# Mixture-of-experts tile loop: second-layer weights and bias read at a register address instead of from a staged copy

## The diff under test

The ScalarE copy of W2 and b2, its buffers and its semaphore go. In `output` TensorE reads the tile's expert number into a register and gives the four matmuls a moving operand in `wall` at an address from it. In `copy_y` VectorE does the same for b2. ScalarE no longer waits for the weights before it turns its share of the sorted rows, and TensorE waits for the weights and for `experts` once, ahead of the first tile.

```diff
--- before.py
+++ after.py
@@ -74,7 +74,6 @@
     O_B1, O_W2, O_B2 = W1W, W1W + B1W, W1W + B1W + W2W
     WW = O_B2 + D
     ST1 = W1W + B1W
-    ST2 = W2W + D
 
     def q_tiles(kt):
         return max(0, kt - 1), min(QT, kt + 2)
@@ -167,16 +166,13 @@
         shift2 = mv[:, :, 0]
         mhalf = sb("mhalf", [P, NT])
 
-        pool_ws = sb("pool_ws", [P, 2 * ST1 + 2 * ST2 + 2 * F])
+        pool_ws = sb("pool_ws", [P, max(2 * ST1 + 2 * F, NS * ROW)])
         zs = pool_ws[:, 0:NS * ROW].rearrange("p (j r) -> p j r", r=ROW)
         o = 0
-        stage1, stage2, hid = [], [], []
+        stage1, hid = [], []
         for par in range(2):
             stage1.append(pool_ws[:, o:o + ST1])
             o += ST1
-        for par in range(2):
-            stage2.append(pool_ws[:, o:o + ST2])
-            o += ST2
         for par in range(2):
             hid.append(pool_ws[:, o:o + F])
             o += F
@@ -273,7 +269,6 @@
         zT_act = sem("zT_act")
         gain_made = sem("gain_made")
         w1_staged = sem("w1_staged")
-        w2_staged = sem("w2_staged")
         dest_staged = sem("dest_staged")
         sending = sem("sending")
         h_full = sem("h_full")
@@ -555,15 +550,19 @@
                                           start=True, stop=True)
                 mm.then_inc(h_full, 1)
 
+            def expert_of(j):
+                return pe.value_load(expert[0:1, bass.ds(j, 1)], min_val=0, max_val=E - 1)
+
             def output(j, par):
-                pe.wait_ge(w2_staged, j + 1)
+                e = expert_of(j)
                 pe.wait_ge(h_dve, j + 1)
                 pe.wait_ge(h_act, j + 1)
                 if not isinstance(j, int) or j >= 2:
                     pe.wait_ge(y_copied, j - 1)
                 for c in range(FC):
                     mm = nc.tensor.matmul(ps[:, 4 + par, 0:P], hid[par][:, P * c:P * (c + 1)],
-                                          stage2[par][:, P * c:P * (c + 1)], start=(c == 0), stop=(c == FC - 1))
+                                          wall_flat[:, bass.ds(e * WW + O_W2 + D * c, D)],
+                                          start=(c == 0), stop=(c == FC - 1))
                 mm.then_inc(y_full, 1)
 
             def feed_forward():
@@ -576,6 +575,8 @@
                     mm.then_inc(z_turned, 1)
                 for t in range(FFN_AT - LAG, FFN_AT):
                     weighted(t)
+                pe.wait_ge(experts_done, 1)
+                pe.wait_ge(w_in, 16 * (E + 1))
                 hidden(0, 0)
                 hidden(1, 1)
                 pe.wait_ge(zT_dve, TURNS // 2)
@@ -787,13 +788,14 @@
                 last.then_inc(h_dve, 1)
 
             def copy_y(j, par):
+                e = expert_of(j)
                 dve.wait_ge(y_full, j + 1)
                 if not isinstance(j, int):
                     dve.wait_ge(y_sent[par], 8 * (j - par))
                 elif j >= 2:
                     dve.wait_ge(y_sent[par], 16 * (j // 2))
-                nc.vector.tensor_tensor(ysb[:, par, :], ps[:, 4 + par, 0:P], stage2[par][:, W2W:W2W + D],
-                                        ALU.add).then_inc(y_copied, 1)
+                nc.vector.tensor_tensor(ysb[:, par, :], ps[:, 4 + par, 0:P],
+                                        wall_flat[:, bass.ds(e * WW + O_B2, D)], ALU.add).then_inc(y_copied, 1)
 
             def slot_tile(j, par, before):
                 e = expert_of(j + 2)
@@ -971,26 +973,12 @@
                                                 ACT.Relu, bias=stage1[par][:, F + cc:F + cc + 1])
                 last.then_inc(h_act, 1)
 
-            def expert_of(j):
-                return act.value_load(expert[0:1, bass.ds(j, 1)], min_val=0, max_val=E - 1)
-
-            def stage_2(e, par):
-                nc.scalar.activation(stage2[par], wall_flat[:, bass.ds(e * WW + O_W2, ST2)], ACT.Copy
-                                     ).then_inc(w2_staged, 1)
-
             def turned_rows(n):
                 act.wait_ge(z_turned, n + 1)
                 for c in range(4 * n, min(4 * n + 4, NS)):
                     last = nc.scalar.activation(zT[:, P * c:P * (c + 1)], ps[:, n, P * (c % 4):P * (c % 4) + P],
                                                 ACT.Identity, scale=tile_gain[:, c:c + 1], bias=tile_bias[:, c:c + 1])
                 last.then_inc(zT_act, 1)
-
-            def slot_tile(j, par):
-                e = expert_of(j + 1)
-                relu_half(j, par)
-                if not isinstance(j, int) or j >= 1:
-                    act.wait_ge(y_copied, j)
-                stage_2(e, 1 - par)
 
             act.wait_ge(qk0_full, 1)
             high_part(0, 0, bank(4))
@@ -1012,21 +1000,15 @@
                     task("max_t", 0)
             for t in range(END + 1):
                 if t == FFN_AT:
-                    act.wait_ge(experts_done, 1)
-                    e = [expert_of(j) for j in range(2)]
                     act.wait_ge(gain_made, 2)
+                    act.wait_ge(zs_in, 16)
                     turned_rows(1)
-                    act.wait_ge(z_turned, TURNS)
-                    act.wait_ge(dest_copied, 1)
-                    act.wait_ge(w_in, 16 * (E + 1))
-                    stage_2(e[0], 0)
                     turned_rows(3)
                     relu_half(0, 0)
-                    stage_2(e[1], 1)
                     turned_rows(5)
                     with act.Fori(0, (NS - 1) // 2) as i:
-                        slot_tile(2 * i + 1, 1)
-                        slot_tile(2 * i + 2, 0)
+                        relu_half(2 * i + 1, 1)
+                        relu_half(2 * i + 2, 0)
                 u, kt = divmod(t, QT)
                 if t >= 1:
                     for kind, arg in tasks_at(t - 1):
```

## What the kernel has to compute

```python
xn = _layernorm(x)                                  # x: 4 x 512 tokens, 128 features
s = attention(xn)                                   # 16 heads of 8, window of 128
# feed forward, one of E = 8 experts for each token, F = 512
es = argmax(xn @ centroids.T)
alpha = sigmoid(the winning affinity)
h = relu(_layernorm(xn, ln_g[e], ln_b[e]) @ w1[e].T + b1[e])
ye = xn + h @ w2[e].T + b2[e]                       # rows with es == e
f = alpha * ye + (1.0 - alpha) * xn
return x + s * silu(f)
```

## Baseline

| | |
|---|---|
| median of 3 runs | 280.03 us |
| lowest to highest | 279.74 to 284.65 us |
| span of the profiled execution | 283.7 us |
| busy: PE / DVE / ACT / POOL | 240.1 / 205.1 / 167.6 / 148.0 us |
| chain of waits, largest shares | PE 47%, DVE 17%, issue 13%, DMA 8% |
| ACT copies `pool_ws<-wall`, 24 of them | 17.7 us, 737 ns each |

### One profiled run, no edit

How to read it: one execution, slowest core, us unless ns; L and a number is a source line. 1 busy time by engine, 2 the same in 40 slices (tenths; PEclk the granted TensorE clock), 3 DMA queues, 4 the chain that set the end, 5 groups by cost and what they waited for, 6 DMA issues and landing times.

```text
span 283.7 us, 5396 instructions
## 1 busy us (share of the span) xinstructions
PE 240.1 (85%) x1621; PEld 169.4 (60%) x1621; DVE 205.1 (72%) x493; ACT 167.6 (59%) x431; POOL 148.0 (52%) x204
## 2 busy tenths in 40 slices
PE   0375889996999998999498999979996999899973
PEld 0245456464656574666498899965673766475532
DVE  5989498998677775574465666667786679978781
ACT  1041666574666875674465666657773586587940
POOL 8663952442658776333034656563640763966530
PEclk9995978998589999799689999999997599999995
DMA  6038329177143149275200010101553210100511
GB/s 181 15 61 102 60 70 148 41 156 134 45 124 106 40 113 233 69 197 164 78 12 28 28 37 28 37 28 47 161 94 37 68 29 0 42 1 5 149 37 37
DMA packets 22613, 21.56 MB, mean 76 GB/s; under 512 B 2448, under 2 KB 17936, under 8 KB 22592
## 3 DMA queue, kind: packets, MB, share of 16 engines
q1 hardware_dynamic: 21104, 17.95, 27.6%
q0 software_dynamic: 1488, 3.35, 4.9%
HBM read 9.74 MB, written 5.13 MB: 52 GB/s over the span
## 4 chain that ended last, share of the span: by engine, by line
PE 47%; DVE 17%; issue 13%; DMA 8%; SPq 4%; POOL 4%; ACT 4%; POOLq 1%; DVEq 0%; ACTq 0%
PE ps L487 13%; PE ps L468 11%; PE ps L498 11%; DVE mneg L677 6%; DVE xn L659 4%; DMA f_dram<-ysb,dest 3%; SPq L364 3%; DMA kst<-khl 3%; DMA wall<-in_w_ffn_dram 2%; PE ps L444 2%; PE ps L531 2%; PE ps L540 2%; ACT probs L924 2%; POOL f_dram L1090 1%; PE ps L451 1%
## 5 line engine op out<-in xcount | busy, mean ns | idle before, releaser
L924 ACT ACTIVATE probs<-ps 128x256 f32<-128x256 f32 (+1 forms) x256 | 100.8, 443 | 53.3 <-PE ps L487 51.3
L677 DVE TENSOR_REDUCE mneg<-ps 128x1 f32<-128x384 f32 (+1 forms) x192 | 103.6, 594 | 32.6 <-PE ps L468 31.1
L487 PE MATMUL ps<-qst,kst 97*128 97x256 f32 (+1 forms) x256 | 93.0, 377 | 1.8 <-DVE ysb L795 1.4
L468 PE MATMUL ps<-kst,qst 96*128 96x256 f32 (+1 forms) x256 | 75.8, 352 | 7.8 <-issue 4.0
L487 PEld LDWEIGHTS ps<-qst,kst 97*128 97x128 f32 x256 | 51.0, 203 | 39.1 <-ACT probs L924 22.1
L468 PEld LDWEIGHTS ps<-kst,qst 96*128 96x128 f32 x256 | 49.5, 208 | 16.6 <-issue 8.4
L1072 POOL TENSOR_SCALAR_AFFINE_SELECT probs<-probs 128x512 f32<-128x512 f32 x48 | 30.5, 636 | 55.0 <-ACT probs L924 54.7
L498 PE MATMUL ps<-probs,vp 128*32 128x256 f32 (+1 forms) x512 | 50.1, 468 | 0.6 <-ACT oT L933 0.3
L1078 POOL TENSOR_SCALAR_AFFINE_SELECT probs<-probs 128x512 f32<-128x512 f32 x48 | 30.8, 642 | 19.8 <-ACT probs L924 19.7
L1090 POOL DMA_INDIRECT f_dram<-ysb,dest x23 | 22.7, 987 | 32.5 <-POOL dest L1086 18.0
L553 PE MATMUL ps<-zT,pool_ws 128*128 (+1 forms) x184 | 26.7, 293 | 5.3 <-DVE pool_ws L780 5.3
(11 more groups left out here) (120 smaller groups left out, 241.1 us busy)
## 6 DMA issues: line engine op xcount, KB each, us to landing
wall<-in_w_ffn_dram SPq DMA_DIRECT2D x8, 514.0 KB, 4.5
qst<-qhl SPq DMA_DIRECT2D x96, 32.0 KB
kst<-khl SPq DMA_DIRECT2D x9, 256.0 KB, 5.8
xn<-in_x_dram SPq DMA_DIRECT2D x8, 256.0 KB, 3.2
z_dram<-pool_ws SPq DMA_DIRECT2D x1, 1483.5 KB, 10.9
pool_ws<-z_dram SPq DMA_DIRECT2D x1, 1483.5 KB, 8.9
zrow<-f_dram SPq DMA_DIRECT2D x4, 256.0 KB, 3.9
kst<-khl POOLq DMA_DIRECT2D x3, 256.0 KB, 6.6
```

The costliest lines, as they stand in the source:

```text
L468: mm = nc.tensor.matmul(ps[:, SM + n % RINGS, w * i:w * (i + 1)], qst[0:96, r, j, P * qt:P * (qt + 1)], kst[0:96, b % 2, g, P * lo:P * hi] ...
L487: nc.tensor.matmul(ps[:, st_bank(n), 0:P * (hi - lo)], kst[0:97, b % 2, g, P * kt:P * (kt + 1)], qst[0:97, u % QRING, j, P * lo:P * hi], s ...
L677: nc.vector.tensor_reduce(dst, src, AX.X, ALU.max, negate=True).then_inc(s_max, 1)
L924: nc.scalar.activation(probs[:, t % RING, j, 0:P * (hi - lo)], ps[:, st_bank(n), 0:P * (hi - lo)], ACT.Exp, scale=SCALE).then_inc(exp_done, 1)
```

## A guess before measuring

The prediction took TensorE and GpSimd's chain to bound the tile loop at about 2.05 us a tile. From 280.0 us it added 6.9 for TensorE's load and took off 0.5 at the edges: 286.4, predicted as 286.5 us, range 280.0 to 296.0.

## Timing with the edit

Change in run time: +2.3%.

The kernel with the change took 287.22 us in the median of 4 runs (285.53 to 287.66), the kernel before 280.6 us beside it. The ratio is 1.0227, with a 95% interval of 1.017 to 1.0284. So the change makes the kernel slower, by 0.7 to 2.8 per cent if both intervals are taken together. Ratios are taken over undisturbed executions alone (in the second comparison 5 of 6 of the changed kernel and 4 of 11 of the kernel before), so they can differ from the quotient of two medians.

What follows compares the result with a forecast made beforehand.

Steps and rivals of the forecast that it cites:

- ScalarE's 17.7 us of copies shorten nothing but the edges: Tile loop: removing 24 staging copies of 737 ns from ScalarE, not a bound, saves at most 0.5 us at the edges.
- The loop before was held by TensorE and GpSimd together at about 2.05 us a tile: Tile loop: TensorE, busy 33.67 of 35 us, and GpSimd's scatter chain, 2.06 us between scatters, together set the pace.
- TensorE's load leaves 0.3 us unhidden in each tile, 6.9 us in all: Ahead of each tile's four matmuls: queued work hides part of the load and arithmetic; 0.3 us shows, 23 times.
- VectorE's second load hides in its wait for the scatter, and TensorE is slower anyway: VectorE in the loop: 0.54 us idle hides the load in one tile of two; in the other TensorE is slower.
- The sum: Whole kernel: 280.0 + 6.9 - 0.5 = 286.4 us; chance 0.58 of being slower by over 2%.

Runs made afterwards that it cites:

- the second comparison: The changed kernel, unedited, measured again beside the kernel before in more rounds: ratio 1.0158 (1.0067 to 1.0249), two tiles 4.34 us.

## Review

### Why the predicted number held and its mechanism did not

The main cause of the loss is the second register load of the expert number that VectorE does in each tile, to find b2. With this load alone (W2 still staged, TensorE without a load) two tiles of the loop took 4.35 us, with the whole change 4.34 us, in the kernel before 4.06 us. With a third such load they took 5.61 us. Over the 20 tiles that the steady loop goes through that is 10 x 0.28 = 2.8 us. The prediction put this load at nothing and reached its number by another load, on TensorE, that costs next to nothing in the loop.

- **ScalarE's 17.7 us of copies shorten nothing but the edges: right, with the edges sized too low.** With both new loads taken out and the copies gone the loop still took 4.06 us for two tiles, and the stage, from the first copy of W1 to attention's return, fell from 52.4 to 51.0 us. Forecast were at most 0.5 us there, it was 1.4.
- **The loop before was held by TensorE and GpSimd together at about 2.05 us a tile: right for GpSimd, wrong for TensorE.** 2.03 us were measured. GpSimd's chain (0.97 us of scatter, 0.19 to 0.27 us of copy, 0.82 us from the copy to the next scatter) was without a gap in the kernel before, with TensorE's load alone and without loads, and all three ran at the same pace within 0.02 us a tile. No run shortened GpSimd's chain, so its hold on the pace is supported and not isolated. TensorE did not hold it: at full clock, ahead of the steady loop, it did a tile in 1.79 us (first layer at 146.38, the next tile's at 148.17). Its 33.67 busy us of 35 were read as having no room, but it had about a quarter of a microsecond in each tile.
- **TensorE's load leaves 0.3 us unhidden in each tile, 6.9 us in all: wrong.** This is the term that made the forecast. TensorE reading W2 in place, with its load, and b2 still staged, kept the loop at 4.06 to 4.10 us, against 4.06 to 4.07: 0 to 0.03 us for two tiles where 0.6 were forecast. In that run's first tiles at full clock a tile took 1.79 us, as without the load, so load (303 ns) and arithmetic (151 ns) were hidden whole there. In the steady loop VectorE did begin to wait for TensorE, so not all of the load need be hidden in it, but the pace lost no more than these 0.03 us. The 0.3 us rested on no row: the 0.20 us of idle TensorE that it leaned on stands at the turn of the loop in a kernel where TensorE loads no expert number. The load shows ahead of the first output, where nothing is queued: 1.33 us of idle TensorE against 0.27 us before. The stage went from 52.4 to 53.6 us, so the term measures about 1.2 us, once, and not 6.9. That is one profile, and the clock is in it: TensorE stayed at the low clock (0.50) for about 9.8 us of the stage, in the kernel before for 6 to 6.6 us.
- **VectorE's second load hides in its wait for the scatter, and TensorE is slower anyway: wrong.** Its relu and addition stood 0.58 us apart in one tile and 1.15 us in the other, of which 0.54 us were waiting. With the load they stand 1.06 and 0.97 us apart: one tile gets 0.48 us longer, and the other, which had the wait to give, only 0.18 us shorter. VectorE had 23.3 us of work in 35, which looked like room. But it also idles while its sequencer does register work: the profile writes that time as "issue", and it was there before, 0.33 and 0.48 us ahead of each relu. A further load on VectorE lengthened the "issue" ahead of the addition by 0.63 to 0.64 us.
- **The sum.** Forecast were 6.4 us more. In the profiles the stage grew by 3.0 us (52.4 and 52.3 us before, 55.6 and 55.2 us after), near the sum of its parts, 2.8 us for VectorE's load and 1.2 us for TensorE's less 1.4 us for the copies. The measured ratios were 1.0227 (1.017 to 1.0284) and, in more runs, 1.0158 (1.0067 to 1.0249), of 280.6 us 6.4 and 4.4 us. The parts add up only roughly, since each is one profile and TensorE's run had lost most of ScalarE's copy too. So the predicted 286.5 us met the first median of 287.2 us by luck: its one large term, TensorE's 6.9 us, was wrong and happened to have the size of the whole, and the load that costs most stood at nothing.
- **What stays open.** The 1.4 to 3.4 us between the stage and the ratios. Outside the stage the two kernels do the same work, and the same stretch of attention took 8.9 us in one execution of the changed kernel and 11.5 us in another, at granted clocks of 1.00 and 0.74. Identical code gave a ratio of 0.9905 with an interval that leaves out 1. In the longer comparison the medians of all executions lie only 1.65 us apart (286.35 and 284.70 us), less than the stage's own 3.0. Both profiles of the changed kernel reached the stage later (139.5 us) than the two of the kernel before (138.3 and 135.6 us), but the kernel with VectorE's load alone, which is the kernel before up to that point, reached it at 141.6 us. One execution differs from the next there by more than the change could be seen by, so a loss outside the stage is not shown.

The chain of waits of the changed kernel names the scatter's DMA with 9% of the span, and 49.7% in nine microseconds of the loop. That reading leads astray here: a third load on VectorE slowed the loop at once. The chain names the landing, at 161.82 us, of the scatter started at 159.59, but the program waits there only for the scatter two tiles before, and that through GpSimd's copy of the offsets, which had run at 160.55. VectorE's addition ended at 161.16 and the scatter began at 161.94, 0.78 us later. With the third load, where the profile names the addition itself, the distance was the same (162.29 to 163.08 us). So the addition came last.

### What to carry to other kernels

Replacing a copy by a read at a register address moves work from a data path into sequencers. Count the loads of each engine's sequencer, find what that engine has queued while it does them, and take "issue" in the idle column as time in use: an engine that is busy for two thirds can be full. Here TensorE, with eight matmul records queued, hid such a load; VectorE, whose operations take 0.3 to 0.6 us with a wait or register work between them, paid 0.28 us for two of them while it still had a wait of 0.54 us to give, and 0.635 us for each one after that. A busy share of 96% (33.67 of 35 us) is no proof that an engine sets the pace either: look for a stretch where nothing holds it, and read how fast it goes there.

### What the runs showed of the hardware

- A register load of one number costs VectorE more than its record. The records are 308 ns for the load, 190 ns for the arithmetic and 23 ns for the assert, 0.52 us together; one more of them made each tile 0.635 us longer. The Trainium skill, in "DMA: Bandwidth & Descriptors", section "Latency and other measured facts", gives about 600 ns as the floor of a `tensor_load`. The added time of 0.635 us for the load with its arithmetic and assert is near that; the record of the load alone (308 ns) is not.
- A register load on TensorE cost nothing that shows where matmuls were queued (1.79 us a tile at full clock with it and without), and about 1.1 us where none were (0.05 us from the end of what it waited for to the first matmul without it, 1.12 us with it), though its records are 303, 151 and 18 ns.
- The same copy of 516 columns on VectorE took 0.64 us in one tile of two of the kernel before, where GpSimd's small copy of the offsets started 0.40 us after it (160.17 and 160.57), and 0.43 us in the other, where that copy started after its end (162.11 and 162.66). With TensorE's load alone GpSimd's copy started earlier in it, and VectorE's got longer with the distance: 0.43 us at 0.17 and 0.21 us, 0.48 at 0.26, 0.54 at 0.31, 0.61 at 0.39. GpSimd's own copy took 0.25 to 0.30 us in such a tile and 0.19 to 0.20 otherwise. With the whole change GpSimd's copy started first (158.57 and 158.68), VectorE's stayed at 0.43 us and its mean in the loop fell from 522 to 429 ns, which bought nothing, since the next relu starts 1.12 us after the copy's start either way. The Trainium skill, in "SBUF — State Buffer", section "SBUF: two separate sides", has the two engines share a pair of ports under an exclusive lock: whichever starts first keeps the pair for the whole instruction, and the other blocks. That each copy took longer where the two overlapped agrees with a shared port, but by that rule VectorE's copy, the first to start before the change, would have kept its 0.43 us, and it took 0.64. Whether this copy runs in a mode that uses both of VectorE's port pairs, which the page makes a condition, was not separated here, so the ports are not shown as the cause.
